# The gate over the row sum turned by a trip through DRAM, and the padding written behind the final counts

## The chip, the cores and the metric

One core of a Trainium2 chip runs the whole program. The metric is the device time of one execution in microseconds (us). The kernel before takes 482.42 us (median of three runs, 481.95 to 482.5). All numbers of the profile come from one further execution under the hardware profiler. TensorE is called PE, VectorE DVE, ScalarE ACT, GpSimd POOL and SyncE SP.

## The reference

A decoder layer on 8 sequences of 256 tokens with 128 features, in float32, each part on a layer-normalised input and added to the residual:

```python
x = x + attention(layernorm(x))      # RMS norm, 16 heads of 64, causal softmax, gate, output projection
x = x + retention(layernorm(x), ctx) # 16 heads of 8, decaying mask, keys and values from ctx
x = x + experts(layernorm(x))        # 12 experts, 128 -> 512 -> 128, the 3 best per token, softmax weights
```

The part of the attention that matters here, for each head:

```python
sim  = q @ k.T * SCALE, masked
attn = softmax(sim)                  # exponentials over their row sum
out  = sigmoid(x @ Wg)[head] * (attn @ v)
```

So every row of `attn @ v` is multiplied by one number per token and head: the gate over the row sum. In the expert part each token goes to 3 of 12 experts; the kernel sorts copies of the tokens by expert and runs tiles of 256 or 128 rows of one expert each.

## The kernel before, in words

Every engine has its own program, an order of work written out by hand; the programs meet at semaphores only. The attention runs through 8 batches with 8 steps each; in step s of a batch one pair of heads (s) is scored. The work is spread over three steps. PE, in step s: `scores` of pair s, `qk_of` of pair s+1, `turn` of pair s-1 and `weigh` of pair s-2. DVE, in step s: `ratio` of pair s-1, `maxima` of pair s, `scale_out` of pair s-2. ACT: `qk_out` of s+1, the exponentials (`probs`) of s, which also leave the row sums in `total`, and `pT_out` of s-1. The retention and the routing of the batches before are woven into the same steps; POOL does their products (`keys`, `queries`, `outer`, `retained`) and sends the rows of the tokens to the DRAM table `tokens_by_expert` (`send`).

The number per token and head is at hand with tokens on partitions, while `attn @ v` comes out of `weigh` turned: on partition h*64+d, with the 256 tokens along the row. To bring the one to the other, `ratio` (L1296) writes gate/row sum 64 times side by side into `rg` (128x256), and `turn` (L928) transposes the two halves of `rg` on PE, behind the six transposes of the exponentials, into the fourth quarter of the banks `tb_a` and `tb_b`. `pT_out` (L720) copies both banks, 512 columns each, to `pT`; `weigh` multiplies with three quarters of it, and `scale_out` (L1306) multiplies the outcome with the fourth into `oT`.

SP's program (L362) issues nearly all loads: at the start x, the attention's weights, tables, the first `ctx_b`, then the experts' biases and weights (`bdn_sb`, `wup_all`, `wdn_all`), all in one go; then in a loop `ctx_b` of each further batch as soon as POOL's products no longer need the buffer (`p_kv`). In the last batch, when the counts up to batch 6 are known (`v_pad`), it writes 12 pieces of 768 rows of padding behind the rows of each expert (L408 to L410), and POOL waits for these (`padded`, L577) before it sends batch 6. Then come the loads of the experts' tiles, `load(n)` (L386): tiles 0 to 6 when a first plan is there, 7 to 9 with the next plan, 10 to 34 with the last plan and when all rows of tokens have landed (L404). PE turns tile n+1 (`turn_tokens`, L1117) ahead of tile n's products, and each tile's load must have landed by then. The first two plans hold full tiles only; from tile 10 on a tile may end in padding.

## Time and profile before

| | |
|---|---|
| median of three runs | 482.42 us (481.95 to 482.5) |
| profiled execution | 481.87 us, span of its instructions 480.0 us |
| TensorE's mean granted clock | 0.973 |
| busy shares | PE 93%, DVE 76%, ACT 70%, POOL 52% |
| moved by DMA | 31.68 MB, 43877 packets |

Times in the profile are counted from the first instruction. The busy time of an engine is the union of its instructions; matmuls are pipelined, so that the durations of single ones overlap, and the chain of waits shows what each adds. Batch 0 of the attention runs until about 50 us, the last batch from about 300 to 340 us, and the expert tiles from there to about 458 us; then the results are gathered, added and stored.

### The profile page before, as it was taken

Reading aid. Unit: us, or ns where it says so; the run is one execution under the profiler, and the core shown is the slowest. Engines: PE = TensorE matmul, PEld = TensorE weight load, DVE = VectorE, ACT = ScalarE, POOL = GpSimd, SP = SyncE. Lnnn points to the kernel's source line nnn. Section 1 sums busy time; section 2 is a strip of 40 time slices with the busy share of each in tenths; the row PEclk is TensorE's granted clock in tenths of the full one; section 3 lists DMA queues with packets and bytes.
Section 4 is the critical chain, followed back from the end, with each engine's and each line's share of the span. In section 5 each row is a group of like instructions: output and inputs, shape, how many; then the busy total and the mean of one; then the engine's idle time right before and its main releaser. Section 6 shows DMA issues by size and latency. Waiting matters only on the chain.

```text
span 480.0 us, 12430 instructions
## 1 busy us (share of the span) xinstructions
PE 444.8 (93%) x3664; PEld 375.6 (78%) x3664; DVE 366.0 (76%) x1225; ACT 335.2 (70%) x1041; POOL 248.6 (52%) x368
## 2 busy tenths in 40 slices
PE   7899999999999999999999999886887999999970
PEld 6677878787887887778788788764656999999970
DVE  3776678897898888879789888979687757755665
ACT  3899877876877878687697788544355777776650
POOL 5220033558268376645826836665383756675650
PEclk9999999999999999999999999987998999999995
DMA  8990000000000000000000000895101133322158
GB/s 266 368 289 15 1 2 2 0 28 11 6 16 22 6 11 22 11 0 28 11 6 16 17 11 2 202 189 110 36 24 44 54 102 88 84 65 69 51 146 210
DMA packets 43877, 31.68 MB, mean 66 GB/s; under 512 B 3795, under 2 KB 40071, under 8 KB 43840
## 3 DMA queue, kind: packets, MB, share of 16 engines
q1 hardware_dynamic: 39936, 24.22, 20.1%
q0 software_dynamic: 3472, 6.49, 4.3%
q10 hardware_dynamic: 432, 0.53, 0.3%
q8 instruction: 17, 0.28, 0.2%
q14 instruction: 20, 0.16, 0.1%
HBM read 18.91 MB, written 13.04 MB: 67 GB/s over the span
## 4 chain that ended last, share of the span: by engine, by line
PE 56%; POOL 13%; DVE 11%; issue 10%; ACT 5%; DMA 2%; SPq 2%; POOLq 0%; ACTq 0%; DVEq 0%
PE zb L882 6%; PE zb L1171 5%; PE ob L953 5%; PE ob L1171 5%; PE sc L924 5%; PE xb L1027 5%; POOL kv L535 3%; POOL tokens_by_expert L571 3%; PE tb_a L937 2%; PE xb L1002 2%; PE tb_b L937 2%; PE sc L882 2%; PE sc L1141 2%; POOL kq L499 2%; SPq L432 2%
## 5 line engine op out<-in xcount | busy, mean ns | idle before, releaser
L638 POOL DMA_INDIRECT results_by_token<-y_sb,row_i x59 | 59.5, 1009 | 34.4 <-DVE y_sb L1682 15.0
L708 ACT ACTIVATE qk<-zb 128x512 f32<-128x512 f32 x64 | 38.0, 594 | 49.5 <-PE zb L882 48.8
L715 ACT ACTIVATE p_sb<-sc,nmx 128x128 f32<-128x128 f32 x128 | 47.5, 371 | 20.4 <-DVE nmx L1290 19.9
L717 ACT ACTIVATE p_sb<-sc,nmx 128x256 f32<-128x256 f32 x128 | 61.6, 481 | 0.0
L558 POOL TENSOR_TENSOR spare_p<-tri 128x1 f32<-128x1 f32 x36 | 7.2, 201 | 103.9 <-DVE xn L1374 67.7
L924 PE MATMUL sc<-qk 64*128 64x256 f32 (+1 forms) x512 | 58.2, 346 | 0.5 <-ACT qk L708 0.5
L953 PE MATMUL ob<-pT,v_sb 128*64 128x256 f32 (+1 forms) x512 | 56.4, 342 | 0.4 <-DVE oT L1308 0.4
L571 POOL DMA_INDIRECT tokens_by_expert<-packed,slot_i x48 | 47.7, 993 | 8.9 <-issue 8.0
L924 PEld LDWEIGHTS sc<-qk 64*128 64x128 f32 x512 | 45.5, 192 | 3.7 <-ACT qk L708 0.6
L953 PEld LDWEIGHTS ob<-pT,v_sb 128*64 128x64 f32 x512 | 31.4, 137 | 19.3 <-issue 8.7
L1308 DVE TENSOR_TENSOR oT<-ob,pT 128x256 f32<-128x256 f32 x64 | 26.9, 421 | 23.2 <-PE ob L953 22.5
L1290 DVE TENSOR_REDUCE nmx<-sc 128x2 f32<-128x512 f32 x64 | 43.4, 678 | 0.0
L724 ACT ACTIVATE pT<-tb_a 128x512 f32<-128x512 f32 x64 | 39.3, 614 | 2.7 <-PE tb_b L942 2.7
L724 ACT ACTIVATE pT<-tb_b 128x512 f32<-128x512 f32 x64 | 39.9, 623 | 0.0
L1303 DVE TENSOR_TENSOR rg<-rr,gate 128x256 f32<-128x256 f32 x64 | 35.4, 553 | 2.2
L882 PE MATMUL zb<-xT_hi,wqk_hi 128*128 128x256 f32 x112 | 35.8, 319 | 0.0
L937 PE MATMUL tb_a<-ident,p_sb 128*128 128x128 f32 x192 | 32.3, 277 | 1.4 <-ACT pT L724 1.3
L815 ACT ACTIVATE hT<-sc,bup_sb 128x256 f32<-128x256 f32 (+1 forms) x72 | 26.0, 438 | 8.9 <-PE sc L1141 5.8
L1171 PE MATMUL zb<-wdn_all,hT 128*128 x248 | 30.7, 275 | 1.5 <-ACT hT L815 1.5
L937 PE MATMUL tb_b<-ident,p_sb 128*128 128x128 f32 x192 | 31.8, 275 | 0.0
L882 PE MATMUL zb<-xT_hi,wqk_lo 128*128 128x256 f32 x112 | 31.5, 281 | 0.0
L882 PE MATMUL zb<-xT_lo,wqk_hi 128*128 128x256 f32 x112 | 31.3, 279 | 0.0
(310 smaller groups left out, 1308.2 us busy)
## 6 DMA issues: line engine op xcount, KB each, us to landing
tokens_by_expert<-padding SPq DMA_DIRECT2D x12, 390.0 KB, 7.3
xg<-tokens_by_expert SPq DMA_DIRECT2D x24, 130.0 KB, 2.2
wup_all<-in_L_ffn_Wup SPq DMA_DIRECT2D x1, 3072.0 KB, 15.8
wdn_all<-in_L_ffn_Wdown SPq DMA_DIRECT2D x12, 256.0 KB, 5.0
wkv_sb<-in_L_attn_Wkv SPq DMA_DIRECT2D x2, 512.0 KB, 6.1
ctx_b<-in_ctx SPq DMA_DIRECT2D x8, 128.0 KB, 2.1
out<-x_all SPq DMA_DIRECT2D x4, 256.0 KB, 3.4
results_by_token<-y_sb,row_i POOLq DMA_INDIRECT x59, 2.3
```

Of the source, the lines that this page charges most:

```text
L571: pool.indirect_dma_start(out=xs, out_offset=bass.IndirectOffsetOnAxis(ap=slot_i[:, t, k:k + 1], axis=0), in_=packed[:, t, k, :], in_offse ...
L638: pool.indirect_dma_start(out=ys, out_offset=bass.IndirectOffsetOnAxis(ap=row_i[:, u, a:a + 1], axis=0), in_=y_sb[:, u, a, :], in_offset=None,
L708: act.activation(qk[:, :, :].rearrange("p h j -> p (h j)"), zb[:, :], ACT.Copy).then_inc(a_qk, 1)
L715: act.activation(p_sb[:, w, h, 0:P], sc[:, k, S:S + P], ACT.Exp, bias=nmx[:, w, 0, n:n + 1], accum_out=total[:, w, 0, h:h + 1])
L717: act.activation(p_sb[:, w, h, P:3 * P], sc[:, k, 0:S], ACT.Exp, bias=nmx[:, w, 1, n:n + 1], accum_out=total[:, w, 1, h:h + 1]).then_inc(a ...
L724: ins = act.activation(pT[:, s % 2, h, :], tb[h][:, :], ACT.Copy)
L882: ins = pe.matmul(o, lhs[l], rhs[m], start=(n == 0), stop=(last and n == 2), skip_group_check=True)
L924: ins = pe.matmul(sc[:, score_bank(w, h), o:o + n], qk[r, 0, t * P:(t + 1) * P], qk[r, 1, 0:n], start=False, stop=(t == 0), skip_group_che ...
L937: pe.transpose(tb[h][:, k * P:(k + 1) * P], p_sb[:, s % 2, h, k * P:(k + 1) * P], ident[:, :])
L953: ins = pe.matmul(ob[h * DH:(h + 1) * DH, t * P:S], v_sb[:, t, 2 * s + h, :], pT[:, s % 2, h, t * S:(2 + t) * P], start=(t == 0), stop=(t ...
L1171: ins = pe.matmul(ffn_out(n)[:, a * D:(a + 1) * D], hT[:, n % 2, k, a * P:(a + 1) * P], wdn_all[:, bass.ds(e, 1), k, :].rearrange("p a d - ...
L1290: dve.tensor_reduce(nmx[:, w, 1, :], sc[:, w:w + 2, 0:S], AX.X, ALU.max, negate=True).then_inc(v_nm, 1)
```

## The change

For every pair but the last one of the last batch (`turned` is true for that alone) `ratio` writes gate/row sum once, as 4 numbers per partition, into `scales`. SP waits for it, stores it to a DRAM buffer `scale_rows` in the order head, token, waits for the landing, and issues two loads, each of one head's 256 numbers to 64 partitions of `scaleT`. `scale_out` waits for both loads and multiplies by `scaleT`. PE's `turn` has no transposes of `rg` there and no wait for DVE; `pT_out` copies 384 columns and waits for `weigh` in place of `scale_out`. There are two buffers each of `scales`, `scale_rows` and `scaleT`, for even and odd pairs.

SP's queue now serves the pairs in order, through all batches. The experts' biases, the weights `wup` in quarters and `wdn` in thirds are issued behind the pairs of batch 0, one portion each. `ctx_b` of batch b is issued behind pair 2 of that batch. The padding is 128 rows for each expert, written when the counts of all batches are final, between the loads of tiles 9 and 10; tile 10's load waits for it, and POOL no longer does.

```diff
@@ -38,7 +38,7 @@
 CAP = N + SLOTS
-PAD = 2 * S + SLOTS
+PAD = P
 ROWS = E * CAP + SLOTS
@@ -138,7 +138,9 @@
         rr = sb("rr", [P, T, 2])
-        rg = sb("rg", [P, 2, T, P])
+        rg = sb("rg", [P, T, P])
+        scales = sb("scales", [P, 2, 2, T])
+        scaleT = sb("scaleT", [P, 2, S])
         oT = sb("oT", [P, PAIRS, T, P])
...
@@ -286,6 +288,11 @@
         LAST_CHAIN = 3
+        UP_PART, DOWN_PART = E // 4, E // 3
+
+        def turned(b, s):
+
+            return isinstance(b, int) and b == B - 1 and s == PAIRS - 1
...
@@ -371,16 +380,37 @@
             sp.dma_start(bup_rows[:, :], f_bup.rearrange("e (c p) -> (e c) p", p=P)).then_inc(ld_wo, 16)
-            sp.dma_start(bdn_sb[:, :, :], f_bdown.rearrange("(a e) d -> a e d", a=1).broadcast_to([P, E, D])).then_inc(ld_bd, 16)
-
-            sp.dma_start(wup_all[:, :, :], f_wup.rearrange("e d n -> d e n")).then_inc(ld_up, 16)
-            for e in range(E):
-                sp.dma_start(wdn_all[:, e, :, :], f_wdown[e].rearrange("(c p) d -> p c d", p=P)).then_inc(ld_dn, 16)
+
+            def scale_row(b, s):
+                w = s % 2
+                sp.wait_ge(v_rg, at(b, PAIRS, s + 1))
+                wait(sp, row_in[w], at(b, 32 * (PAIRS // 2), 32 * (s // 2)))
+                sp.dma_start(scale_rows[w].rearrange("h (t p) -> p h t", p=P), scales[:, w, :, :], allow_slow_non_contiguous=True).then_inc(row_out[w], 16)
+                sp.wait_ge(row_out[w], at(b, 16 * (PAIRS // 2), 16 * (s // 2 + 1)))
+                wait(sp, v_norm, at(b, PAIRS, s - 1))
+                for h in range(2):
+                    sp.dma_start(scaleT[h * DH:(h + 1) * DH, w, :], scale_rows[w, h:h + 1, :].broadcast_to([DH, S])).then_inc(row_in[w], 16)
+
+            def weights(s):
+                if s == 0:
+                    sp.dma_start(bdn_sb[:, :, :], f_bdown.rearrange("(a e) d -> a e d", a=1).broadcast_to([P, E, D])).then_inc(ld_bd, 16)
+                elif s < 5:
+                    e = slice((s - 1) * UP_PART, s * UP_PART)
+                    sp.dma_start(wup_all[:, e, :], f_wup[e].rearrange("e d n -> d e n")).then_inc(ld_up, 16)
+                else:
+                    for e in range((s - 5) * DOWN_PART, (s - 4) * DOWN_PART):
+                        sp.dma_start(wdn_all[:, e, :, :], f_wdown[e].rearrange("(c p) d -> p c d", p=P)).then_inc(ld_dn, 16)
             ctx_v = ctx.rearrange("b (t p) d -> b p t d", p=P)
-            with sp.Fori(0, B - 1) as i:
-                sp.wait_ge(p_kv, at((i, 1), T, 0))
-                sp.dma_start(ctx_b[:, :, :], ctx_v[bass.ds(i + 1, 1)].rearrange("a p t d -> p (a t) d")).then_inc(ld_ctx, 16)
+            for b in range(B):
+                for s in range(PAIRS):
+                    if not turned(b, s):
+                        scale_row(b, s)
+                    if b == 0:
+                        weights(s)
+                    elif s == 2:
+                        sp.wait_ge(p_kv, b * T)
+                        sp.dma_start(ctx_b[:, :, :], ctx_v[b]).then_inc(ld_ctx, 16)
@@ -402,18 +432,19 @@
                     sp.wait_ge(dispatched, (1 + B * T * TOPK) * 16)
+                    sp.wait_ge(padded, E * 16)
                 sp.dma_start(xg[:, u, 0:halves(n), :], xs[bass.ds(r, halves(n) * P), :].rearrange("(a p) w -> p a w", p=P)).then_inc(ld_e[u], 16)
-            sp.wait_ge(v_pad, 1)
-            with sp.Fori(0, E) as i:
-                r = sp.value_load(pad_row[0:1, bass.ds(i, 1)], min_val=0, max_val=E * CAP - PAD)
-                sp.dma_start(xs[bass.ds(r, PAD), :].rearrange("(a p) w -> p a w", p=P), padding[:, :, :]).then_inc(padded, 16)
             sp.wait_ge(v_first, 1)
...
                 load(n)
+            sp.wait_ge(v_pad, 1)
+            with sp.Fori(0, E) as i:
+                r = sp.value_load(pad_row[0:1, bass.ds(i, 1)], min_val=0, max_val=E * CAP - PAD)
+                sp.dma_start(xs[bass.ds(r, PAD), :], padding[:, 0, :]).then_inc(padded, 16)
             sp.wait_ge(v_plan, 1)
...
@@ -573,8 +604,6 @@
             def begin(b):
-                if b == B - 2:
-                    pool.wait_ge(padded, E * 16)
                 pool.wait_ge(v_slot, at(b, 1, 1))
@@ -719,9 +748,10 @@
                 act.wait_ge(pe_T, at(b, PAIRS, s + 1))
-                wait(act, v_norm, at(b, PAIRS, s - 1))
+                wait(act, pe_PV, at(b, PAIRS, s - 1))
+                n = (BLOCKS + turned(b, s)) * P
                 for h in range(2):
-                    ins = act.activation(pT[:, s % 2, h, :], tb[h][:, :], ACT.Copy)
+                    ins = act.activation(pT[:, s % 2, h, 0:n], tb[h][:, 0:n], ACT.Copy)
                 ins.then_inc(a_PT, 1)
...
@@ -934,12 +964,12 @@
                     for k in range(BLOCKS):
-                        pe.transpose(tb[h][:, k * P:(k + 1) * P], p_sb[:, s % 2, h, k * P:(k + 1) * P], ident[:, :])
-                if b == B - 1 and s == PAIRS - 1:
+                        ins = pe.transpose(tb[h][:, k * P:(k + 1) * P], p_sb[:, s % 2, h, k * P:(k + 1) * P], ident[:, :])
+                if turned(b, s):
                     turn_tokens(0)
-                pe.wait_ge(v_rg, at(b, PAIRS, s + 1))
-                for t in range(T):
-                    ins = pe.transpose(tb[t][:, BLOCKS * P:], rg[:, s % 2, t, :], ident[:, :])
+                    pe.wait_ge(v_rg, at(b, PAIRS, s + 1))
+                    for t in range(T):
+                        ins = pe.transpose(tb[t][:, BLOCKS * P:], rg[:, t, :], ident[:, :])
                 ins.then_inc(pe_T, 1)
@@ -1300,13 +1330,21 @@
                 link(dve.reciprocal(rr[:, :, :], total[:, s % 2, :, :]))
-                dve.tensor_tensor(rg[:, s % 2, :, :].rearrange("p t (h d) -> p t h d", h=2), bc(rr[:, :, :], 3, DH),
-                                  bc(gate[:, :, 2 * s:2 * s + 2], 3, DH), ALU.mult).then_inc(v_rg, 1)
+                g = gate[:, :, 2 * s:2 * s + 2]
+                if turned(b, s):
+                    dve.tensor_tensor(rg[:, :, :].rearrange("p t (h d) -> p t h d", h=2), bc(rr[:, :, :], 3, DH), bc(g, 3, DH), ALU.mult).then_inc(v_rg, 1)
+                    return
+                wait(dve, row_out[s % 2], at(b, 16 * (PAIRS // 2), 16 * (s // 2)))
+                dve.tensor_tensor(scales[:, s % 2, :, :], rr[:, :, :].rearrange("p t h -> p h t"), g.rearrange("p t h -> p h t"), ALU.mult).then_inc(v_rg, 1)
...
                 dve.wait_ge(pe_PV, at(b, PAIRS, s + 1))
-                dve.tensor_tensor(oT[:, s, :, :], ob[:, 0:S].rearrange("p (t i) -> p t i", t=T),
-                                  pT[:, s % 2, :, BLOCKS * P:], ALU.mult).then_inc(v_norm, 1)
+                if turned(b, s):
+                    by = pT[:, s % 2, :, BLOCKS * P:]
+                else:
+                    dve.wait_ge(row_in[s % 2], at(b, 32 * (PAIRS // 2), 32 * (s // 2 + 1)))
+                    by = scaleT[:, s % 2, :].rearrange("p (t i) -> p t i", t=T)
+                dve.tensor_tensor(oT[:, s, :, :], ob[:, 0:S].rearrange("p (t i) -> p t i", t=T), by, ALU.mult).then_inc(v_norm, 1)
@@ -1687,7 +1725,6 @@
                     dve.wait_ge(v_filled, B - 1)
-                    dve.tensor_copy(pad_row[:, :], filled[:, :]).then_inc(v_pad, 1)
                 step(b, b - 1, None, None, s, link)
@@ -1718,6 +1755,7 @@
             route_c(b, link)
+            dve.tensor_copy(pad_row[:, :], filled[:, :]).then_inc(v_pad, 1)
             later_plan(3, link)
...
             results(2)
```

## Rows read from the trace of the kernel before

**Rows 1.** The page: busy time by engine, and the chain by engine.
```profile
PE 444.8 (93%) x3664; PEld 375.6 (78%) x3664; DVE 366.0 (76%) x1225; ACT 335.2 (70%) x1041; POOL 248.6 (52%) x368
...
PE 56%; POOL 13%; DVE 11%; issue 10%; ACT 5%; DMA 2%; SPq 2%; POOLq 0%; ACTq 0%; DVEq 0%
```

**Rows 2.** Busy time by stage: stretch and its length, engines (instructions), clock, DMA share, GB/s.
```profile
16.50:33.00 16.50, 15.46 (x127) 12.31 (x127) 12.96 (x39) 13.89 (x48) 5.64 (x7) 1.00 1.08 337
154.00:192.00 38.00, 37.86 (x332) 30.55 (x332) 31.81 (x102) 31.05 (x103) 21.55 (x33) 1.00 0.04 14
324.00:328.00 4.00, 0.86 (x8) 0.62 (x6) 3.86 (x7) 0.60 (x1) 3.65 (x4) 1.00 0.97 156
328.00:332.00 4.00, 3.13 (x18) 2.00 (x20) 3.82 (x14) 2.22 (x10) 1.65 (x3) 0.53 0.20 45
380.00:390.00 10.00, 10.00 (x71) 9.44 (x70) 5.53 (x24) 7.21 (x17) 4.98 (x6) 1.00 0.38 104
```

**Rows 3.** The chain, 153 to 156 us: start, length, what.
```profile
154.69 0.11 PE tb_a L942
154.79 0.11 PE tb_b L942
```

**Rows 4.** Waits (total, times, longest); line L1303 (duration ns, first and last start).
```profile
PE tb_a L942 <- DVE rg L1303: 6.8, 2, 4.0
...
L1303 DVE TENSOR_TENSOR rg<-rr,gate x64: 424/425/2070, 16.3 to 337.2; 128x256 f32<-128x256 f32 x64
```

**Rows 5.** DVE in order of time, batch 3: start, length, line, tiles.
```profile
157.69 0.97 DVE L1303 TENSOR_TENSOR rg<-rr,gate 128x256 f32<-128x256 f32 x1
...
165.01 0.42 DVE L1308 TENSOR_TENSOR oT<-ob,pT 128x256 f32<-128x256 f32 x1
```

**Rows 6.** DMA issues: tiles, queue, count, KB each, median us from issue to landing.
```profile
xg<-tokens_by_expert SPq DMA_DIRECT2D x24, 130.0 KB, 2.2
...
wq_sb<-in_L_attn_Wq ACTq DMA_DIRECT2D x1, 512.0 KB, 4.1
...
normw_sb<-in_L_attn_norm_w ACTq DMA_DIRECT2D x1, 0.5 KB, 6.0
```

**Rows 7.** SP's queue in order of time: start, length until the last ends, issues.
```profile
1.30 0.46 SPq L366 DMA_DIRECT2D wkv_sb<-in_L_attn_Wkv  x1
...
301.11 20.32 SPq L410 DMA_DIRECT2D tokens_by_expert<-padding  x12
```

**Rows 8.** DVE in order of time, batch 0 (in brackets: idle before, and releaser).
```profile
22.02 0.42 DVE L1303 TENSOR_TENSOR rg<-rr,gate 128x256 f32<-128x256 f32 x1
...
41.37 0.43 DVE L1303 TENSOR_TENSOR rg<-rr,gate 128x256 f32<-128x256 f32 x1
...
52.03 0.42 DVE L1308 TENSOR_TENSOR oT<-ob,pT 128x256 f32<-128x256 f32 x1 [1.01 <-PE ob L953]
52.91 0.69 DVE L1313 COPY v_sb<-zb 128x512 f32<-128x512 f32 x1 [0.46 <-PE zb L882]
```

**Rows 9.** DVE in order of time, last batch and the last counts.
```profile
304.84 0.42 DVE L1303 TENSOR_TENSOR rg<-rr,gate 128x256 f32<-128x256 f32 x1
...
313.80 0.67 DVE L1356 TENSOR_TENSOR prod<-xb,qt 128x512 f32<-128x512 f32 x1
...
333.64 0.42 DVE L1303 TENSOR_TENSOR rg<-rr,gate 128x256 f32<-128x256 f32 x1
...
372.18 0.16 DVE L1424 TENSOR_SCALAR result_row<-result_row 128x6 int32<-128x6 int32 x1
```

**Rows 10.** POOL in order of time, last batch.
```profile
307.64 0.74 POOL L497 TENSOR_TENSOR kq<-ctx_b,tab 128x256 f32<-128x256 f32 x1
...
311.94 0.72 POOL L502 TENSOR_TENSOR qt<-kq 128x256 f32<-128x256 f32 x1
```

**Rows 11.** PE in order of time: the turning of tiles 0 and 10.
```profile
338.56 0.38 PE L1125 MATMUL sc<-ident,xg 128*128 128x128 f32 x2
...
390.34 0.38 PE L1125 MATMUL sc<-ident,xg 128*128 128x128 f32 x2
```

More of the change, by code:

```diff
@@ L186, in decoder @@
         packed = sb("packed", [P, T, TOPK, ROW])
-        padding = sb("padding", [P, PAD // P, ROW])
+        padding = sb("padding", [P, HALVES, ROW])
         count = sb("count", [P, E])
@@ L300, in decoder @@
             sem(n) for n in ("ld_x", "ld_xs", "ld_wq", "ld_wk", "ld_wv", "ld_wo", "ld_n", "ld_g", "ld_tab", "ld_bd", "ld_ctx", "ld_up", "ld_dn", "stored"))
+        row_out, row_in = ([sem(f"{name}{w}") for w in range(2)] for name in ("row_out", "row_in"))
         ld_e = [sem(f"ld_e{u}") for u in range(DEPTH)]
@@ L328, in decoder @@
         xs = nc.dram_tensor("tokens_by_expert", (ROWS, ROW), F32, kind="Internal").ap()
+        scale_rows = nc.dram_tensor("scale_rows", (2, 2, S), F32, kind="Internal").ap()
         ys = nc.dram_tensor("results_by_token", (TOPK * N, D), F32, kind="Internal").ap()
@@ L477, in _ @@
             pool.memset(padding[:, :, D + 1:ROW], 0.0).then_inc(tables_ready, 1)
-            pool.iota(padding[:, :, D:D + 1].bitcast(I32), [[0, PAD // P], [0, 1]], base=SKIP, channel_multiplier=0).then_inc(tables_ready, 1)
+            pool.iota(padding[:, :, D:D + 1].bitcast(I32), [[0, HALVES], [0, 1]], base=SKIP, channel_multiplier=0).then_inc(tables_ready, 1)
             pool.affine_select(out=upto[:, :, :], in_=upto[:, :, :], compare_op=ALU.is_ge, fill=0.0, base=0,
@@ L483, in _ @@
             pool.wait_ge(tables_ready, 7)
-            pool.dma_start(xs[E * CAP:ROWS, :].rearrange("(a p) w -> p a w", p=P), padding[:, 0:SLOTS // P, :]).then_inc(dispatched, 16)
+            pool.dma_start(xs[E * CAP:ROWS, :].rearrange("(a p) w -> p a w", p=P), padding[:, :, :]).then_inc(dispatched, 16)
             pool.memset(spare_p[:, :], 0.0)
@@ L824, in up_high @@
                     act.wait_ge(v_first, 1)
-                    act.wait_ge(ld_up, 16)
+                    act.wait_ge(ld_up, 16 * (E // UP_PART))
                 if n == EARLY:
```

## The prediction

> **What bounds the kernel now.** I read the page's busy shares and its chain first, then a table by stage, then the chain, the waits and each engine's order of work in the places that the diff touches. The page says that TensorE is busy 93% of the span and carries 56% of the chain that ended last [rows 1]. An average can mislead, so the stages come next: in a steady stretch of the attention (154 to 192 us) PE is busy 37.86 of 38 us while DVE has 31.81, ACT 31.05 and POOL 21.55, and in the expert stage (380 to 390 us) PE is busy 10.00 of 10 [rows 2]. So in both stages time on PE is time on the path. The exception is the last batch: from 324 to 328 us PE has 0.86 of 4 us and DVE 3.86; there DVE sets the pace, and in the next 4 us the granted clock is 0.53, about TensorE's lower level of 1.2 GHz [rows 2].
>
> **Sum.** It is made against the profiled execution: span 480.0 us, 481.87 with what lies around it. The median of the runs is 482.42, 0.55 above; I add that at the end.
>
> **A, what goes from TensorE, batches 1 to 6.** Two transposes of `rg` per pair go. One shows 0.27 us in a list of instructions, but PE overlaps them; in the chain each takes 0.11 us [rows 3]. So a pair gives 0.22 us, and 6 batches of 8 pairs give 48 x 0.22 = 10.5 us. Below: nothing, if the new wait sets the pace instead. Above: ACT copies 384 columns for 512 and DVE multiplies 4 numbers for 256 per partition, which may shorten PE's short waits on them; I bound that at 0.1 us a pair, 5 us. I take 10.5. PE's wait for `rg` goes too; over the whole run it was only 2 waits, 6.8 us together, both in the last batch [rows 4].
>
> **What the pair waits for instead.** The 4 numbers go out by one store, SyncE waits for it, and issues two loads; `scale_out` waits for both. In place of the wait on PE's transposes there is a round trip. Cover: in a dense stretch `rg` begins at 157.69 (0.97 long) and the multiplication of that pair at 165.01, so 6.35 us [rows 5]. Price: the store moves 512 pieces of 4 bytes; no row shows that. Nearest is the 130 KB load of 256 rows, 2.2 us [rows 6]; from below the same less the 0.4 us that its 133 KB take at 337 GB/s [rows 2], 1.8, and from above the 6.0 us of `normw_sb`, 128 pieces of 4 bytes behind another load [rows 6]. I take 2.3. SyncE then issues two loads at 0.5 us each (0.46 and a gap) [rows 7], and they land after 2.1, between 1.8 and 2.2 again. With 0.15 for waking up: 2.3 + 0.15 + 0.5 + 2.1 = 5.05 us. Speed-up eats about 0.4 of the cover and the shorter DVE instruction gives 0.25 back: 5.05 against 6.2, hidden. SyncE spends about 2.3 + 0.15 + 1.0 = 3.5 us on a pair, the mean step being (337.2 - 16.3) / 63 = 5.1 [rows 4]. What queues behind a late `scale_out` is DVE's next row sum and maxima, hence ACT's exponentials and PE's scores.
>
> The Trainium skill speaks against this step: "DMA: Bandwidth & Descriptors", Rules for kernel authors, says that a non-contiguous last dimension becomes one descriptor per element, and that a transposition by a rearranged access pattern is the slow way (it says 19x). Nothing here shows such a store; by that rule the round trip would not hide, and rival 2 would hold.
>
> **B, batch 0.** Biases and expert weights leave the head of SyncE's queue and are issued one piece behind each pair. From 16.5 to 33 us that traffic moved 337 GB/s [rows 2]: a quarter of wup (786 KB) takes 2.3 us, four experts of wdn (1.05 MB) 3.1. The next pair's store is issued on the same queue behind it. That such a small transfer waits its turn is what ACT's queue shows: 512 KB of `wq_sb` landed after 4.1 us, and 0.5 KB issued behind it after 6.0 [rows 6]. The skill agrees (same page, Queues, rings and completion order: descriptors of a ring are consumed in order); without that order B would be nothing. So from pair 2 a cycle of SyncE is drain + landing + wake + two issues. Landing behind a drain: the 1.8 above (estimate). Cycle: 2.3 + 1.8 + 0.15 + 0.95 = 5.2 us with wup, 6.0 with wdn, against steps of some 3.9 (pair 1's `rg` begins at 22.02, pair 6's at 41.37: five steps) [rows 8]. Pair 1's scales are there at 22.2, its loads and then the first quarter of wup issued by 25.6; four cycles of 5.2 and two of 6.0 lead to 58.4, and pair 7's loads land near 60. Today its multiplication starts at 52.03, and DVE is idle 0.46 us behind it before it copies values that PE needs [rows 8]. Late by 8, less 0.5 that is idle and some product work that PE can do meanwhile: +7. Below -1.5 (store not held, 7 x 0.22 gained), above +12 (landing 0.8 longer in each of six cycles).
>
> **C, last batch.** Four terms. DVE's 0.42 us instruction becomes a small one, of which the last row has 0.16 [rows 9]: pairs 1 to 6, -1.5. Of the 6.8 us that PE waited for `rg`, DVE being the pace, I credit 1: -1. Against it, `ctx_b` of batch 7 is now issued behind pair 2's round trip, not when its buffer comes free: scales at 305.0 (`rg` begins at 304.84 [rows 9]) + 2.3 + 1.1 = 308.4, landed 2.2 later plus the issue: 310.7. POOL begins its work on it at 307.64 today and ends the queries queued behind at 312.66 [rows 10]; 3.1 later is 315.8, and DVE's read of the state at 313.80 waits for that [rows 9]: +2. And tile 0's load stands behind pair 6: scales at 333.9 [rows 9] + 2.3 + 1.1 + 0.8 for the look-up + 2.2 = 340.3, where PE turns tile 0 at 338.56 [rows 11]: +1.5, less at most. Together +1, between -4 and +5.
>
> **D, padding.** Before, 12 pieces of 390 KB went out from 301 us on, under the last batch. Now 12 pieces of 65 KB wait for the final counts, between the loads of tiles 9 and 10, and tile 10's load waits until all are there. Size is not the price: SyncE's loop is. It looks up a row and issues 12 in 20.32 us, 1.7 each [rows 7]. The counts are final at 372.34, the end of the last row [rows 9], the copy ends 0.2 later, the first issue is 1.0 later, the twelfth 11 x 1.7 later: 392.2. Landed + 2.0, tile 10's load + 0.3 + 2.2: 396.7. PE turns tile 10 at 390.34 [rows 11] with no idle time in this stage [rows 2]: +6.4, and nothing behind gives it back. After PE's earlier hole of this kind the lower clock held for most of 8 us [rows 2]; PE's own hole may bring that back: +1 (0 to 3). Together +7.5; 0 if the loop ends unseen.
>
> **Sum:** -10.5 + 7 + 1 + 7.5 = +5; 481.87 + 5 + 0.55 = 487.4, so 487.
>
> **Rivals.** 1, the weights don't hold the stores up (they start and land among them): B is -1.5, the rest as above: 8.5 less, 479, faster. For it: POOL's sends and SyncE's traffic share the engines today. Against: one queue, and ACT's pair of rows. 0.22.
> 2, the store is slow. Above 3.5 us it makes the round trip 6.25 and the cover is gone; above 3.9 SyncE's own cycle passes the mean step of 5.1. At 4.5 the cycle is 5.7, 0.6 over the mean step: 55 pairs x 0.6 = +33 in place of A and of C's gains, and with B 7, C 3.5 and D 7.5 about 533; at 3.7, with A lost, 0.3 in half of the 48 pairs (+7), B, C and D as above, 505. For it: 6.0 us for 128 such pieces. Against: that one stood behind 512 KB, and few bytes move here. 0.14.
> 3, the padding's loop is not seen: PE is later at tile 10, or the loop is shorter without a full queue. 7.5 less: 480. For it: only 6.4 of 24.4 us stick out. Against: 1.7 us held while the queue was still empty. 0.10.
> 4, nothing of the sum holds singly but the parts cancel: within 1 us of before. 0.04.
> The forecast has the other 0.50, own range 483 to 494.
>
> **Numbers.** A difference of 0.2% (1 us) is about what can be told from none. Slower: 0.50 x 0.92 + 0.14 + 0.02 = 0.62. Same: 0.05. Faster: 0.22 + 0.07 + 0.04 of the forecast's tail: 0.33. The range reaches down to rival 1 with ACT's and DVE's relief added (475) and up to the mild form of rival 2 (505).
>
> **What would show it.** A: no transposes of `rg` but in the last pair, and a steady batch 8 x 0.22 = 1.8 us shorter. Round trip: from the end of the small product on DVE to the landing of the second load, 5 us; DVE idle before `oT` for a DMA in batches 1 to 6 would mean rival 2. B: in batch 0 the time from issue to landing of the stores 4 us and more, and DVE idle before `oT` of pairs 3 to 7. C: POOL's keys idle for `ctx_b`, and PE or DVE for tile 0. D: PE idle some 6 us before it turns tile 10, with a lower clock behind. If PE doesn't stop there, or batch 0 ends on time, the forecast fails.

## The result and the profile after

The changed kernel takes 867.89 us (median of ten runs, 862.22 to 871.16), the kernel before beside it 482.46. The ratio is 1.795, 95% interval 1.790 to 1.801. The forecast was 487 with a range of 475 to 505: a loss of 5 us, where it is 385, and of another kind.

The page after, against [rows 1]: busy time by engine, the granted clock in 40 slices, the packets, the chain by engine and by what it stood on, and the costliest group with the idle time before it.

```profile
PE 544.9 (63%) x3538; PEld 446.9 (52%) x3538; DVE 337.7 (39%) x1225; ACT 327.5 (38%) x1041; POOL 243.3 (28%) x368
...
PEclk9776678766865778675759785867686758899997
...
DMA packets 79591, 36.10 MB, mean 42 GB/s; under 512 B 39123, under 2 KB 75783, under 8 KB 79552
...
DMA 70%; SPq 12%; PE 11%; issue 4%; DVE 2%; ACT 1%; POOL 1%; DVEq 0%; ACTq 0%; POOLq 0%
DMA scale_rows<-scales 67%; SPq L392 8%; PE ob L1201 2%; PE zb L1201 2%; PE sc L912 1%; SPq L463 1%; DMA ctx_b<-in_ctx 1%; SPq L446 1%; SPq L402 1%; DMA pT<-results_by_token 1%; PE tb_b L912 1%; PE tb_a L912 1%; PE sc L1155 1%; DMA xg<-toke
...
L1347 DVE TENSOR_TENSOR oT<-ob,scaleT 128x256 f32<-128x256 f32 x63 | 26.7, 424 | 419.4 <-DMA scaleT<-scale_rows 410.0
```

Before, PE carried 56% of the chain; now a transfer of 2 KB carries 67%. DVE stood idle 410 us before the multiplication of 26.7 us. The same stretch as in [rows 2] (154 to 192 us) shows that no engine is the bound; PE, with gaps, is granted 0.68, between its two levels:

```profile
154.00:192.00 38.00, 25.53 (x155) 19.78 (x156) 13.46 (x51) 13.79 (x51) 4.81 (x11) 0.68 0.13 16
```

The chain after in order of time (start, length, what) shows the whole kernel from 16 to 703 us in a few lines:

```profile
406.80 9.43 DMA scale_rows<-scales
416.24 0.02 issue
416.25 0.45 SPq L392
416.70 0.05 issue
416.75 0.59 SPq L392
...
417.44 9.92 DMA scale_rows<-scales
```

One store lands after 9.4 us, SyncE issues the two loads, and the next store, whose numbers have long been there, is issued at 417.44, at once. DVE in order of time shows the other side: the product is written at 411.53, its store stands behind the one under way.

```profile
411.53 0.16 DVE L1338 TENSOR_TENSOR scales<-rr,gate 128x4 f32<-128x4 f32 x1
...
420.52 0.42 DVE L1347 TENSOR_TENSOR oT<-ob,scaleT 128x256 f32<-128x256 f32 x1 [7.27 <-DMA scaleT<-scale_rows]
```

The DMA issues after, against [rows 6] (KB of one, median us from issue to landing):

```profile
xg<-tokens_by_expert SPq DMA_DIRECT2D x24, 130.0 KB, 2.3
...
scaleT<-scale_rows SPq DMA_DIRECT2D x126, 64.0 KB, 3.6
scale_rows<-scales SPq DMA_DIRECT2D x63, 2.0 KB, 9.6
```

From one store's issue to the next one's are 11.07 us in the mean (62 intervals, 7.8 to 11.9 of each being the landing), against steps of 5.1 before. The 62 intervals are 686 us together: the stores fill the span from the first issue at 16.4 to the last at 702.5. For landings of stores SyncE waited 547 us in all, for the numbers to be stored only twice, 11 us.

Five of e5's ten runs took over 1.5% longer than its fastest and stand in no time or ratio of it here; its profiled run (488.69 us) is one of them, so that its row is rough. By stage, from the end of the last `oT` of each batch (worked out from DVE in order of time; us):

| kernel | batch 0 ends | six middle batches | last batch | behind it | span |
|---|---|---|---|---|---|
| before | 52.5 | 242.5 | 47.0 | 138.1 | 480.0 |
| after | 121.0 | 515.1 | 86.0 | 143.9 | 866.0 |
| e2, 16-byte pieces | 71.0 | 232.2 | 52.7 | 144.0 | 499.8 |
| e3, no trip | 51.1 | 232.5 | 45.4 | 141.5 | 470.4 |
| e4, padding alone | 52.5 | 242.5 | 47.2 | 143.5 | 485.6 |
| e6, pieces 512 bytes apart | 72.9 | 232.6 | 55.1 | 147.9 | 508.4 |
| e5, weights one expert a pair | 57.5 | 234.9 | 48.9 | 145.6 | 486.9 |
| e9, weights on ScalarE's queue | 60.7 | 232.0 | 51.4 | 144.5 | 488.6 |
| e12, no weights in batch 0 | 51.4 | 234.5 | 48.9 | 146.3 | 481.1 |
| e8, numbers in place | 60.8 | 244.9 | 50.8 | 141.2 | 497.7 |
| e10, mixed | 53.4 | 234.4 | 49.0 | 140.5 | 477.4 |
| e11, mixed, store as changed | 58.4 | 519.1 | 49.8 | 137.7 | 765.0 |

### The profile page after: what moved, and what is told of

Its sections match the earlier page's. It is cut to its first block, busy times and chain, and to the rows that moved or that the text cites. A ratio compares the mean times of both kernels' runs of the same rounds, so it can differ in the third digit from the quotient of the medians.

```text
span 866.0 us, 12579 instructions
## 1 busy us (share of the span) xinstructions
PE 544.9 (63%) x3538; PEld 446.9 (52%) x3538; DVE 337.7 (39%) x1225; ACT 327.5 (38%) x1041; POOL 243.3 (28%) x368
## 2 busy tenths in 40 slices
DMA packets 79591, 36.10 MB, mean 42 GB/s; under 512 B 39123, under 2 KB 75783, under 8 KB 79552
## 4 chain that ended last, share of the span: by engine, by line
DMA 70%; SPq 12%; PE 11%; issue 4%; DVE 2%; ACT 1%; POOL 1%; DVEq 0%; ACTq 0%; POOLq 0%
DMA scale_rows<-scales 67%; SPq L392 8%; PE ob L1201 2%; PE zb L1201 2%; PE sc L912 1%; SPq L463 1%; DMA ctx_b<-in_ctx 1%; SPq L446 1%; SPq L402 1%; DMA pT<-results_by_token 1%; PE tb_b L912 1%; PE tb_a L912 1%; PE sc L1155 1%; DMA xg<-tokens_by_expert 1%; SPq L447 1%
## 5 line engine op out<-in xcount | busy, mean ns | idle before, releaser
L1347 DVE TENSOR_TENSOR oT<-ob,scaleT 128x256 f32<-128x256 f32 x63 | 26.7, 424 | 419.4 <-DMA scaleT<-scale_rows 410.0
L983 PE MATMUL ob<-pT,v_sb 128*64 128x256 f32 (+1 forms) x512 | 76.1, 432 | 154.5 <-DVE oT L1347 154.5
L983 PEld LDWEIGHTS ob<-pT,v_sb 128*64 128x64 f32 x512 | 42.1, 174 | 182.1 <-issue 151.6
L737 ACT ACTIVATE qk<-zb 128x512 f32<-128x512 f32 x64 | 38.2, 597 | 198.3 <-PE zb L912 198.2
L954 PE MATMUL sc<-qk 64*128 64x256 f32 (+1 forms) x512 | 80.2, 440 | 0.5 <-ACT qk L737 0.5
L954 PEld LDWEIGHTS sc<-qk 64*128 64x128 f32 x512 | 63.6, 253 | 5.5 <-ACT qk L737 0.6
L746 ACT ACTIVATE p_sb<-sc,nmx 128x256 f32<-128x256 f32 x128 | 60.8, 475 | 0.0
L575 POOL TENSOR_TENSOR sum<-prod 128x256 f32<-128x256 f32 x30 | 21.8, 726 | 121.1 <-DVE prod L1394 120.9
L1057 PE MATMUL xb<-kv_hi,tri_r 128*128 128x512 f32 x28 | 17.8, 636 | 53.1 <-DVE prod L1394 53.1
L912 PEld LDWEIGHTS zb<-xT_hi,wqk_hi 128*128 128x128 f32 x112 | 27.9, 249 | 39.9 <-DVE v_sb L1351 27.4
L948 PE MATMUL sc<-mask,pick 64*128 64x128 bf16 x256 | 28.9, 254 | 28.7 <-ACT p_sb L746 27.7
L967 PE MATMUL tb_a<-ident,p_sb 128*128 128x128 f32 x192 | 41.4, 337 | 0.0
```

Source lines behind the costliest of these rows:

```text
L737: act.activation(qk[:, :, :].rearrange("p h j -> p (h j)"), zb[:, :], ACT.Copy).then_inc(a_qk, 1)
L746: act.activation(p_sb[:, w, h, P:3 * P], sc[:, k, 0:S], ACT.Exp, bias=nmx[:, w, 1, n:n + 1], accum_out=total[:, w, 1, h:h + 1]).then_inc(a ...
L912: ins = pe.matmul(o, lhs[l], rhs[m], start=(n == 0), stop=(last and n == 2), skip_group_check=True)
L954: ins = pe.matmul(sc[:, score_bank(w, h), o:o + n], qk[r, 0, t * P:(t + 1) * P], qk[r, 1, 0:n], start=False, stop=(t == 0), skip_group_che ...
L967: ins = pe.transpose(tb[h][:, k * P:(k + 1) * P], p_sb[:, s % 2, h, k * P:(k + 1) * P], ident[:, :])
L983: ins = pe.matmul(ob[h * DH:(h + 1) * DH, t * P:S], v_sb[:, t, 2 * s + h, :], pT[:, s % 2, h, t * S:(2 + t) * P], start=(t == 0), stop=(t ...
```

## The experiments

**What a small store costs by itself: e1 and e7.** To the kernel before, transfers from a constant tile were added on SyncE's queue, each issued when the one before had landed.

```diff
+            def alone(out, in_):
+                sp.dma_start(out, in_, allow_slow_non_contiguous=True).then_inc(probed[0], 16)
+                count[0] += 16
+                sp.wait_ge(probed[0], count[0])
```

> The kernel before, with SyncE issuing ten transfers one at a time, each waited for, in three places of the attention where its queue is idle: 512, 256 and 128 pieces of 4 bytes to neighbouring places in DRAM; 512 pieces 64 bytes apart; 512 pieces 512 bytes apart; 128 pieces of 16, of 64 and of 512 bytes; a load of one 512-byte row to 64 partitions, and of 64 bytes to 64. Theory 'pieces': landing grows with their number wherever they go: about 9.5 us for 512 in all three spacings, 5.5 for 256, 3.5 for 128 whatever their size. Theory 'neighbours': what is slow is many pieces falling close together in DRAM: 9.5 for 512 neighbours, about half for 256, but 2 to 3 us for the 512 that lie 512 bytes apart. Theory 'small writes': any piece under 512 bytes is slow by itself, whatever the number: 8 us or more for all stores but the one of 512-byte pieces, which takes 2. The loads: 2 us. The whole kernel within 2 us of before in every theory.

SyncE's queue in e1, first round (start, length of the issue); a transfer's time is the difference to the next start:

```profile
37.79 0.37 SPq L391 DMA_DIRECT2D packed_rows<-padding  x1
46.44 0.36 SPq L391 DMA_DIRECT2D packed_rows<-padding  x1
56.03 0.33 SPq L391 DMA_DIRECT2D packed_rows<-padding  x1
64.48 0.36 SPq L391 DMA_DIRECT2D apart<-padding  x1
67.21 0.36 SPq L391 DMA_DIRECT2D apart<-padding  x1
69.16 0.33 SPq L391 DMA_DIRECT2D packed_rows<-padding  x1
71.37 0.33 SPq L391 DMA_DIRECT2D lines<-padding  x1
```

512, 256 and 128 pieces of 4 bytes side by side take 8.65, 9.59 and 8.45 us; 512 pieces 64 bytes apart 2.73, 512 bytes apart 1.95; 128 pieces of 16 bytes, side by side again, 2.21 (later rounds 1.59 and 1.41). Neither the number of pieces nor the small size makes the price: it is small pieces that are neighbours in DRAM, though 256 did not take half of what 512 take, as 'neighbours' had it. The whole kernel took 489.59 us in its one run (e7 489.01), 6 more than before and not within 2 as expected; one batch beside the transfers took 43.7 us, not 40.2. So they were alone on SyncE's queue, but the kernel did not run as before around them. The second probe varied the distance and the number:

> The kernel before with transfers put one at a time on SyncE's queue, three rounds of ten, in batches 1, 3 and 5; read from issue to the next issue. Known from e1: 512 pieces of 4 bytes side by side 8.3 to 9.1 us, 128 side by side 7.9 to 8.5, 512 pieces 64 bytes apart 2.7 to 3.1, 128 pieces of 16 bytes 1.4 to 2.2. In this order: 512 x 4 bytes side by side (8 to 9); 512 x 4 bytes side by side, but four in a row from one partition; 128 x 4 bytes side by side (8); 128 x 4 bytes 16 bytes apart; 64 bytes apart; 512 bytes apart; 128 x 8 bytes side by side; 32 x 4, 16 x 4 and 4 x 4 bytes side by side. Theory 'shared line' (pieces that fall into one 64-byte line wait for each other): 16 bytes apart 3 to 8, 64 bytes apart and 512 bytes apart 1.4 to 2, 8-byte pieces 3 to 8, and 32, 16 and 4 pieces much the same as 128, since the waiting is within a line (16 pieces are one line). Theory 'count side by side': the time falls with the number, 32 pieces about 3, 4 pieces 1.4. Theory 'touching': 16 bytes apart is as quick as 64.

The same view of e7, third round:

```profile
219.70 0.47 SPq L387 DMA_DIRECT2D packed_rows<-padding  x1
229.80 0.53 SPq L387 DMA_DIRECT2D far<-padding  x1
236.76 0.34 SPq L387 DMA_DIRECT2D far<-padding  x1
244.10 0.34 SPq L387 DMA_DIRECT2D far<-padding  x1
247.08 0.32 SPq L387 DMA_DIRECT2D far<-padding  x1
248.48 0.32 SPq L387 DMA_DIRECT2D far<-padding  x1
249.88 0.32 SPq L387 DMA_DIRECT2D far<-padding  x1
252.49 0.32 SPq L387 DMA_DIRECT2D far<-padding  x1
256.47 0.31 SPq L387 DMA_DIRECT2D far<-padding  x1
258.83 0.25 SPq L387 DMA_DIRECT2D far<-padding  x1
```

In the order listed: 10.10, 6.96, 7.34; 16 bytes apart 2.98, 64 and 512 bytes apart 1.40 each; 8-byte pieces side by side 2.61; 32 pieces 3.98, 16 pieces 2.36. So 4-byte pieces hold each other up when they lie close together. 'Touching' falls in two rounds of three: 16 bytes apart took 2.0, 3.5 and 3.0 us, 64 bytes apart 3.3, 1.4 and 1.4. 'Shared line' isn't borne out either: the time is not within a line alone, it grows with the number up to 128 pieces, and from 128 to 512 it hardly does (7.0 to 7.3 against 6.7 to 10.1); and pieces of 16 bytes, four of which share 64 bytes, were nearly as quick in e1 as pieces of 64 (1.4 to 2.2 against 1.4 to 1.6). Distances between 16 and 64 bytes were not tried. What does that is left open.

**The same inside the kernel: e2 and e6.** e2 stores each partition's four numbers in one piece, so that the loads bring them in another order:

```diff
-                sp.dma_start(scale_rows[w].rearrange("h (t p) -> p h t", p=P), scales[:, w, :, :], allow_slow_non_contiguous=True).then_inc(row_out[w], 16)
+                sp.dma_start(scale_rows[w].rearrange("h s -> (h s)").rearrange("(p h t) -> p h t", h=2, t=T), scales[:, w, :, :]).then_inc(row_out[w], 16)
```

> The changed kernel with one edit: the store writes each partition's four numbers side by side (128 pieces of 16 bytes in place of 512 of 4), so the numbers arrive in the wrong order. It asks what the rest costs when the store is quick. Theory 'the store alone is to blame', with my other terms kept: landing 2 to 3.5 us, batch 0 late by some 7, tile 10 late by 3 to 6: 478 to 492 us. Theory 'small writes': the store still takes 8 us and more, over 800 us. Theory 'neighbours': four pieces share 64 bytes instead of sixteen, so the store takes 3.5 to 5 us and the kernel 490 to 560.

It took 503.4 us, ratio 1.043 (1.038 to 1.049): 364 us of the loss are gone, but it is 11 above the upper end that I gave. It lies in the range of 'neighbours', but with a landing of 1.9 us (median), not 3.5 to 5. Its six middle batches are 10.3 us shorter than before, as A said; batch 0 (+18.5) and the last batch (+5.7) are later than I had B and C. e6 keeps the 512 pieces of 4 bytes and moves them apart:

```diff
-        scale_rows = nc.dram_tensor("scale_rows", (2, 2, S), F32, kind="Internal").ap()
+        scale_rows = nc.dram_tensor("scale_rows", (2, 2, S, P), F32, kind="Internal").ap()
...
-                sp.dma_start(scale_rows[w].rearrange("h (t p) -> p h t", p=P), scales[:, w, :, :], allow_slow_non_contiguous=True).then_inc(row_out[w], 16)
+                sp.dma_start(scale_rows[w, :, :, 0].rearrange("h (t p) -> p h t", p=P), scales[:, w, :, :], allow_slow_non_contiguous=True).then_inc(row_out[w], 16)
...
-                    sp.dma_start(scaleT[h * DH:(h + 1) * DH, w, :], scale_rows[w, h:h + 1, :].broadcast_to([DH, S])).then_inc(row_in[w], 16)
+                    sp.dma_start(scaleT[h * DH:(h + 1) * DH, w, :], x[b:b + 1, 2 * s:2 * s + 2, :].rearrange("b s d -> b (s d)").broadcast_to([DH, S])).then_inc(row_in[w], 16)
```

> The changed kernel, the store still 512 pieces of 4 bytes, but each piece 512 bytes from the next in DRAM; the two loads read 256 numbers of the input in place of the row sums' numbers, so the factors are wrong. Theory 'neighbours' (it is the place in DRAM, not the number or size of the pieces): the store lands about 2 us after its issue as in the probe, some 0.5 us later than 16-byte pieces, which the middle batches hide: batches of 38.5 to 39.5 us, batch 0 some 3 us later than in e2, time 503 to 512. Theory 'pieces' (512 small pieces cost it anywhere when the other engines work): near 868.

508.96 us, ratio 1.051 (1.046 to 1.057). Its DMA part:

```profile
DMA packets 79591, 36.10 MB, mean 71 GB/s; under 512 B 39131, under 2 KB 75791, under 8 KB 79552
...
scale_rows<-scales SPq DMA_DIRECT2D x63, 2.0 KB, 2.0
```

As many small packets as in the changed kernel (39131 against 39123), and a landing of 2.0 us in place of 9.6. That is the cause, taken apart from number and size (e6's other edit, loads from the input, is not needed for it: e2's loads read the rows just stored). The packets' own records in the two traces show where the time goes. The last of a store's 512 pieces is through 2.5 us after the issue in the changed kernel and 1.3 in e6 (medians); from there until the loads are issued it takes 6.9 us (4.8 to 9.0) and 0.6. So most of the wait stands behind the last packet, before the landing is reported. What is waited for there, no run shows.

**The rest of the change without its store: e3 and e4.** e3 has neither store nor loads nor their waits, and multiplies by ones; e4 is the kernel before with the padding as the change has it and nothing else.

```diff
...
+            dve.memset(scaleT[:, :, :], 1.0)
...
-                    dve.wait_ge(row_in[s % 2], at(b, 32 * (PAIRS // 2), 32 * (s // 2 + 1)))
                     by = scaleT[:, s % 2, :].rearrange("p (t i) -> p t i", t=T)
```

> The changed kernel without the store and the two loads: scale_out multiplies by a tile of ones, so the gate over the row sum is left out of the result; SyncE still waits for each pair's product and issues weights, ctx_b and padding where the change has them. It gives the price of all the rest. My terms: A -10.5, the last batch -2.5, tile 10 late +3.5 to +7.5, batch 0 -1.5: 471 to 476 us. Rival: TensorE's transposes give nothing, since DVE, ACT or POOL takes over as the bound: 482 to 490.

474.43 us, ratio 0.981 (0.977 to 0.985). A's 10 us are real; beside them batch 0 is 1.4 and the last batch 1.6 us shorter, and the stage behind 3.4 longer.

```diff
-PAD = 2 * S + SLOTS
+PAD = P
...
             for n in range(EARLY, NEXT):
                 load(n)
+            sp.wait_ge(v_pad, 1)
+            with sp.Fori(0, E) as i:
+                r = sp.value_load(pad_row[0:1, bass.ds(i, 1)], min_val=0, max_val=E * CAP - PAD)
+                sp.dma_start(xs[bass.ds(r, PAD), :], padding[:, 0, :]).then_inc(padded, 16)
```

> The kernel before with only the padding moved: 128 rows for each expert, written when all counts are final, between the loads of tiles 9 and 10. Theory of my term D: tile 10's load waits for SyncE's loop and TensorE is late at it by 3 to 6.5 us, which nothing gives back: 485 to 490 us. Rival 3: the loop ends unseen: 482, or less if the 4.7 MB that no longer move under the last batch were in its way.

489.34 us, ratio 1.012 (1.008 to 1.016). PE's turning of tiles 9, 10 and 11 in e4, against [rows 11], and the stretch from tile 10 to 11 (busy time of the five engines, then the granted clock):

```profile
387.05 0.38 PE L1124 MATMUL sc<-ident,xg 128*128 128x128 f32 x2
394.30 0.44 PE L1124 MATMUL sc<-ident,xg 128*128 128x128 f32 x2 [3.36 <-DMA xg<-tokens_by_expert]
399.76 0.38 PE L1124 MATMUL sc<-ident,xg 128*128 128x128 f32 x2
```

```profile
394.30:400.00 5.70, 5.70 (x29) 5.11 (x30) 1.78 (x6) 2.61 (x6) 1.19 (x2) 0.70 0.49 110
```

Tiles are 3.73 us apart; tile 10 is 3.5 late, and tile 11 another 1.7 (5.46 apart) under a granted clock of 0.70 after PE's hole. Together 5.2 us.

**What B is made of: e5, e9, e12.** All start from e2. e5 sends one expert's matrix (262 KB) behind each pair of batches 0 to 3 and `ctx_b` behind pair 1; e9 leaves e2's portions and issues them from ScalarE's queue; e12 is e5 without portions in batch 0.

```diff
-                    if b == 0:
-                        weights(s)
-                    elif s == 2:
+                    if b and s == 1:
                         sp.wait_ge(p_kv, b * T)
                         sp.dma_start(ctx_b[:, :, :], ctx_v[b]).then_inc(ld_ctx, 16)
+                    else:
+                        weights(portion)
+                        portion += 1
```

In e9 and in e12, against e2 and e5:

```diff
             for s in range(PAIRS):
...
                 step(0, None, 1, s)
+                weights(s)
```

```diff
-                    else:
+                    elif b:
                         weights(portion)
```

> The changed kernel with the store in 16-byte pieces (e2; the numbers come in a wrong order), and two things changed on SyncE's queue: the experts' weights go out one expert at a time, 262 KB behind each pair of batches 0 to 3, in place of quarters and thirds in batch 0; ctx_b is issued behind pair 1, not pair 2. In e2 batch 0 ended at 71.0 us (before 52.5), the last batch took 52.7 us (before 47.0), the stage behind it 144.0 (before 138.1). Theory: both delays are the order of SyncE's queue, so batch 0 ends between 51 and 55, the last batch takes 45 to 48.5, the stage behind it stays at 143 to 145 (its delay is the padding): span 473 to 482, time 476 to 485. Rival 1, the trip itself is too long for batch 0 (steps of 3.9 us, little other work): batch 0 ends above 60 and the time is 490 or more. Rival 2, the portions now disturb batches 1 to 3: these take over 40 us each where e2 took 38.7.

485.74 us, ratio 1.003 (0.999 to 1.007), 0.7 us above the range: batch 0 ends at 57.5, and batches 1 and 2 take 40.2 and 40.4 (rival 2). The last batch went from 52.7 to 48.9 (e12, with `ctx_b` in the same place, has 48.9 too), so `ctx_b`'s place was 3.8 of C's loss.

> e2 (the changed kernel, 16-byte pieces, numbers in a wrong order) with one thing changed: the same quarters and thirds of the experts' weights in batch 0 are issued by ScalarE on its own DMA queue, behind each step, and not by SyncE between the trips. In e2 batch 0 ended at 71.0 us, in the kernel before at 52.5. Theory 'one queue' (the stores and loads stand behind the weights because they share SyncE's queue): batch 0 ends at 52 to 56, and with the rest as in e2 (batches 38.8, last 52.7, stage behind it 144) the span is 482 to 486, the time 484 to 489. Rival 'shared engines' (the weights hold up other transfers from any queue): batch 0 ends at 64 to 72, time 495 to 505. In between, both have a share. ScalarE's own issues, 0.5 us each, cost batch 0 at most 2 us.

491.76 us, batch 0 ends at 60.7: between the two. Of the 18.5 us, 10.3 go and 8.2 stay. In SyncE's queue no portion stands between the loads and the next store now:

```profile
28.08 0.52 SPq L388 DMA_DIRECT2D scale_rows<-scales  x1
31.69 1.08 SPq L392 DMA_DIRECT2D scaleT<-scale_rows  x2
32.87 0.54 SPq L388 DMA_DIRECT2D scale_rows<-scales  x1
```

The landings are no shorter for it: from a store's issue to that of its loads, the eight pairs of batch 0 take 30.1 us together, in e2 30.2. What has gone is SyncE's time for issuing the portions, 12.5 us in e2's batch 0.

> e5 with one thing changed: no weights at all in batch 0; the portions of one expert (262 KB) go out behind the pairs of batches 1 to 4. Open is what the 8.2 us are that batch 0 was still late in e9 (60.7 against 52.5), where the weights had a queue of their own. Theory 'shared engines': it was the weights' traffic, and without it batch 0 ends at 50.5 to 53.5, batches 1 to 4 take 39.5 to 40.5 each as batches 1 and 2 in e5. Rival 'short steps': steps of 3.9 us are too short for a trip of store, two loads and their landing even when nothing else moves, and batch 0 ends at 56 to 60. The time follows: 480 to 486 by the first, 486 to 492 by the second.

482.72 us, ratio 0.999 (0.996 to 1.001). Batch 0 ends at 51.4 and its eight landings take 16.9 us together, so the 8.2 were the weights' traffic from another queue, not steps too short for the trip; ScalarE's issues have 0.1 us of the chain in e9's batch 0. Batches 1 to 4 took 40.8, 38.2, 39.6 and 38.4.

**A version that beats both: e8, e10, e11.** The numbers can stay in the order of 16-byte pieces if the loads bring all 512 to each partition and DVE picks every fourth:

```diff
-                    sp.dma_start(scaleT[h * DH:(h + 1) * DH, w, :], scale_rows[w, h:h + 1, :].broadcast_to([DH, S])).then_inc(row_in[w], 16)
+                    sp.dma_start(scaleT[h * DH:(h + 1) * DH, w, 0:2 * S - T * h], scale_rows[w:w + 1, :, :].rearrange("w h s -> w (h s)")[:, T * h:].broadcast_to([DH, 2 * S - T * h])).then_inc(row_in[w], 16)
...
-                    by = scaleT[:, s % 2, :].rearrange("p (t i) -> p t i", t=T)
+                    by = scaleT[:, s % 2, :].rearrange("p (i h t) -> p h t i", h=2, t=T)[:, 0, :, :]
```

> A version that computes all of the reference: the store in 16-byte pieces, the two loads bring the whole row of 512 numbers to 64 partitions each (2 KB each, the second one two numbers further on), and DVE's multiplication picks every fourth number; weights and ctx_b as in e5; of the 12 pieces of padding SyncE writes 9 and GpSimd 3. Theory (trip hidden, A's gain stays, D's loop is 3 x 1.56 = 4.7 us shorter than the 3.5 us by which tile 10 was late): batch 0 some 51 to 54, middle batches 38.6 to 39.0 each, last batch 45 to 48, stage behind it 138 to 140: span 466 to 473, time 469 to 476 where before is 482 to 483. Rival 1, loads of 128 KB each lengthen the trip past its cover: middle batches of 40 us and more, time 480 and above. Rival 2, DVE reads every fourth number at a lower rate: the multiplication takes 0.8 us or more in place of 0.42, seen in the last batch, where DVE sets the pace: time 474 to 478.

499.89 us, ratio 1.031 (1.026 to 1.037), a miss. Both rivals came: while the weights move, loads of twice the size make batches 1 and 2 43.7 and 43.8 long (later ones 38.8 to 40.0), and DVE's multiplication takes 0.61 us for 0.42 (rival 2 had 0.8):

```profile
L1359 DVE TENSOR_TENSOR oT<-ob,scaleT 128x256 f32<-128x256 f32 x63 | 38.4, 610 | 51.8 <-DMA scaleT<-scale_rows 38.3 <-PE ob L995 12.5 <-DVE st L1279 0.8
```

The stage behind lost 3.1 us where e2 lost 5.9: with the padding split, PE turns tile 10 3.73 us behind tile 9, in e2 7.32. e10 therefore keeps the kernel before, but for `ctx_b`, which is issued behind pair 1, and uses the trip only where the batches are full:

```diff
-            return isinstance(b, int) and b == B - 1 and s == PAIRS - 1
+            return isinstance(b, int) and (b == 0 and s < PAIRS - 1 or b == B - 1 and s > 1)
```

> Computes all of the reference. The kernel before in everything (weights at the head of SyncE's queue, ctx_b when its buffer is free, padding before the last counts, gate over row sum turned by TensorE in batch 0 and in pairs 2 to 7 of the last batch), and the trip through DRAM only between: the last pair of batch 0, batches 1 to 6, two pairs of the last batch. The store has 16-byte pieces, the loads bring 512 numbers to each partition, DVE picks every fourth (as in e8). Theory (A's gain is real and holds where the trip stands beside full batches; all else of the change was loss): batch 0 ends at 52 to 53.5 as before, batches 1 to 6 take 38.7 to 39.5 each (before 40.3), the last 46.5 to 47.5, the stage behind it 137.5 to 139: span 471 to 477, time 473 to 479, faster than before by 1 to 2%. Rival: the double loads hold up something else (sends, ctx_b), middle batches at 40 or more: time 481 or more.

477.07 us, ratio 0.986 (0.983 to 0.990): faster than before by 1.0 to 1.7%. The middle batches gave 8.1 us; batch 0 lost 1.0, the last batch 2.0 and the stage behind 2.4 of it. These last two need not be the trip's: e7, which there has the kernel before, shows them too (last batch 49.4 us, stage behind 142.0). In both, 10.7 us lie between the turning of tiles 1 and 2, at a granted clock of 0.70, where before has 8.1 at 1.00. e11 puts the change's own store back into e10, with its loads and its multiplication:

```diff
-                sp.dma_start(scale_rows[w].rearrange("h s -> (h s)").rearrange("(p h t) -> p h t", h=2, t=T), scales[:, w, :, :]).then_inc(row_out[w], 16)
+                sp.dma_start(scale_rows[w].rearrange("h (t p) -> p h t", p=P), scales[:, w, :, :], allow_slow_non_contiguous=True).then_inc(row_out[w], 16)
```

> e10 with one thing changed: store, loads and the multiplication as the change has them (512 pieces of 4 bytes side by side, loads of 1 KB, no picking). So B, C and D of the change are all undone and only its trip is left, in batches 1 to 6 and three pairs beside. Theory 'the store's landing alone makes the loss': batches 1 to 6 take 81 to 91 us each as in the changed kernel, batch 0 and the stage behind stay as before: span 730 to 790, time 730 to 790. Rival (weights, ctx_b, padding and the store add up to the loss only together): middle batches under 60 us, time under 600.

769.11 us, ratio 1.591 (1.582 to 1.599). Its chain, by engine and by what it stood on:

```profile
DMA 63%; PE 17%; SPq 8%; DVE 4%; issue 3%; ACT 3%; POOL 1%; ACTq 0%; DVEq 0%; POOLq 0%
DMA scale_rows<-scales 57%; SPq L398 7%; DMA scaleT<-scale_rows 4%; PE zb L1199 3%; PE ob L1199 3%; PE sc L909 1%; PE sc L1169 1%; SPq L458 1%; PE zb L909 1%; PE sc L1153 1%; PE tb_b L909 1%; PE tb_a L909 1%; PE tb_a L1169 1%; PE tb_b L1169
```

With B, C and D of the change undone, its trip alone takes the middle batches from 234.4 to 519.1 us.

## Why the prediction was wrong

**The step that failed is the price of the store.** "Nearest is the 130 KB load of 256 rows, 2.2 us ... I take 2.3." It was 9.5 in the mean (7.8 to 11.9). The choice was wrong in kind: it took a price by bytes, and a load's; no row before shows a store of small neighbouring pieces, so the row that I called nearest said nothing of it. The upper bound of 6.0 was no bound either: `normw_sb` is read from DRAM, not written to it. e6 shows that 2.0 would have been the right price for pieces 512 bytes apart.

**Most of the result follows from that number by rival 2's own rule.** SyncE serves one pair at a time, so its cycle is landing + 0.15 + 1.0; with 9.5 that is 10.65, measured 11.07. Over 55 pairs that is 5.55 us each above the mean step, 305 us, and with B, C and D as rival 2 has them some 806. Most of the other 62 are batch 0's, which is 68.6 us late for B's 7: its cycles are 12.9 us in the mean, with the weights between the pairs. I gave rival 2 0.14 and ended the range at its mild form of 3.7 us; the rule had already said that anything over 3.9 us is paid in 55 pairs, some 55 us for each us of landing. A price that no row showed, with such a slope behind it, needed a range without my upper end. The Trainium skill's sentence on elements as descriptors ("DMA: Bandwidth & Descriptors", Rules for kernel authors) spoke for rival 2, and I gave it no more than that.

Is the number of pieces the price? Before, the DMA part of the page was:

```profile
DMA packets 43877, 31.68 MB, mean 66 GB/s; under 512 B 3795, under 2 KB 40071, under 8 KB 43840
```

Packets under 512 bytes rose from 3795 to 39123, but e6 has 39131 and lands in 2.0 us. The Trainium skill (the same page and section) says that a non-contiguous last dimension becomes one descriptor per element; the packets agree, and its advice against it was right here, though not by their number. The same page of the Trainium skill, Specifications, states that transfers below 512 bytes are read, modified and written. That would fit neighbours that wait for each other, yet 16-byte neighbours land in 1.4 to 2.2 us; the runs leave the mechanism open.

**A was right.** -10.5 forecast; the middle six batches gave 10.0 in e3 and 10.3 in e2, so the new wait is hidden once the store takes 1.9 us: the cover of 6.2 us was read correctly. What ACT's and DVE's shorter instructions have of it no run takes apart. The loads were slower than the 2.1 taken (3.6 after, 2.7 in e6), which the cover bore.

**B was right in kind, and too small.** +7 forecast, bounds -1.5 and +12; in e2, whose stores are quick, batch 0 was 18.5 later. SyncE's cycle, from one store's issue to the next, was 6.5 us with a quarter of `wup` (three from 27.52 to 47.01), not 5.2, and 7.5 to 8.6 with `wdn`, not 6.0. In SyncE's queue of e2:

```profile
27.52 0.51 SPq L388 DMA_DIRECT2D scale_rows<-scales  x1
31.85 1.09 SPq L392 DMA_DIRECT2D scaleT<-scale_rows  x2
32.99 0.58 SPq L399 DMA_DIRECT2D wup_all<-in_L_ffn_Wup  x1
33.67 0.43 SPq L388 DMA_DIRECT2D scale_rows<-scales  x1
```

The landings came out as sized, in part by luck, since the 1.8 is from the same load as the 2.3: 4.2 to 4.9 us behind `wup` and 3.9 to 4.1 behind `wdn`, 26.0 in six cycles, where 2.3 + 1.8 and 3.1 + 1.8 make 26.2. The term left out is SyncE's own time for issuing the portions: two loads and a quarter of `wup` took 1.8 us, not 0.95, and with four experts of `wdn` 3.5 to 4.7; the portions have 10.0 us of the six cycles. Rival 1 fell: the weights do hold the stores up. But order on one queue, without which B "would be nothing", isn't needed for it: from ScalarE's queue they held the stores up as long (30.1 us in batch 0 against 30.2), and 8.2 us of the delay stayed. The Trainium skill states that a ring's descriptors are consumed in order (the same page, Queues, rings and completion order). No run here shows it.

**C** was +1 and is +5.7 in e2. Of its four terms the third was the mechanism: POOL waits for `ctx_b`, which lands some 5 us after its issue at 316.36 (POOL's keys start at 321.35), not 2.2, behind two loads:

```profile
POOL kq L528 <- DMA ctx_b<-in_ctx: 6.0, 1, 6.0
```

The fourth did not come: PE turns tile 0 3.4 us ahead of the end of the last `oT`, as before. With `ctx_b` behind pair 1 (e5) the last batch is 1.9 us late, which is within what e7 shows without any change there (2.4).

**D** was +6.4 and +1 of clock; e4 has 3.5 and 1.7, and its time is +5.9. The loop of twelve took 17.2 us, not 20.3, which is the 3 us less; the clock's share was larger than 1. In the changed kernel the same shows:

```profile
768.07 0.38 PE L1155 MATMUL sc<-ident,xg 128*128 128x128 f32 x2
775.38 0.44 PE L1155 MATMUL sc<-ident,xg 128*128 128x128 f32 x2 [3.42 <-DMA xg<-tokens_by_expert]
780.84 0.38 PE L1155 MATMUL sc<-ident,xg 128*128 128x128 f32 x2
```

Rival 3 falls. With a store of 2 us the four parts give +18.5 - 10.3 + 5.7 + 5.9 = +19.8 (e2), so that even then the forecast of +5 would have been 15 low, most of it B.
